# The attention of eight batches as straight code in place of a loop over six of them, in a fused layer of attention and experts

## The edit

The loop is gone: steps -2 to 64 are all written out for every engine, so that the step number, the batch and every wait's value are constants when the program is built. The branches that told a register from a constant fall away. With them go the `settle` calls in the attention, each of which put a semaphore increment that nobody waits for behind a wait on a register's value. The matmuls, the copies, their order on each engine and what they wait for stay. The loops of the experts stay as well.

```diff
-def attention_steps(eng):
-    for s in range(-2, NP + 1):
-        yield Step(s, s % NP, (s - 9) // NP)
-    with eng.Fori(0, B - 2) as b:
-        for j in range(NP):
-            yield Step(b * NP + (9 + j), (9 + j) % NP, b)
-    for s in range(UNITS - 7, UNITS + 1):
-        yield Step(s, s % NP, (s - 9) // NP)
+def attention_steps():
+    return [Step(s) for s in range(-2, UNITS + 1)]
...
-                for step in attention_steps(dve):
+                for step in attention_steps():
                     n, b = step.number, step.batch
...
                             wait(dve, s_scores, n * 4 + (q + 1))
-                            settle(dve, s_mark)
...
                     act.wait_ge(s_lnb[w], b + 1)
-                    settle(act, s_mark)
                     for i in range(TPB):
-                        last = a.activation(to[:, i, 0:C], tile(x, b, i) if not isinstance(b, int) else x[:, b * TPB + i, :],
+                        last = a.activation(to[:, i, 0:C], x[:, b * TPB + i, :],
```

More of the change, by code:

```diff
@@ L38, with __init__ @@
 class Step:
[L44 to L47, removed]
+    def __init__(self, number):
+        self.number = number
+        self.batch = (number - 9) // NP
+        self.stage = (number - 9) % NP
+        self.parity = number % 2
     def pair(self, offset):
-        return (self.phase + offset) % NP
+        return (self.number + offset) % NP
     def slot(self, offset):
-        return (self.phase + offset) % RAW
+        return (self.number + offset) % RAW
     def at(self, stage):
-        return self.stage == stage and (not isinstance(self.batch, int) or 0 <= self.batch < B - 1)
+        return self.stage == stage and 0 <= self.batch < B - 1
     def norm(self, stage):
-        return self.stage == stage and (not isinstance(self.batch, int) or 0 < self.batch + 2 < B)
-def attention_steps(eng):
-    for s in range(-2, NP + 1):
-        yield Step(s, s % NP, (s - 9) // NP)
-    with eng.Fori(0, B - 2) as b:
-        for j in range(NP):
-            yield Step(b * NP + (9 + j), (9 + j) % NP, b)
-    for s in range(UNITS - 7, UNITS + 1):
-        yield Step(s, s % NP, (s - 9) // NP)
+        return self.stage == stage and 0 < self.batch + 2 < B
+def attention_steps():
+    return [Step(s) for s in range(-2, UNITS + 1)]
 def has_unit(step, offset):
-    return not isinstance(step.number, int) or 0 <= step.number + offset < UNITS
+    return 0 <= step.number + offset < UNITS
 def has_tile(step, q, lag):
-    return not isinstance(step.number, int) or 0 <= 4 * step.number + q - lag < 4 * UNITS
+    return 0 <= 4 * step.number + q - lag < 4 * UNITS
 def projection_bank(n, i, bank_s, bank_m):
-    return bank_s[:, i // 2, i % 2, 0:QKV] if isinstance(n, int) and n < 0 else bank_m[:, 0:QKV]
+    return bank_s[:, i // 2, i % 2, 0:QKV] if n < 0 else bank_m[:, 0:QKV]
 def tiles_of(t, batch):
@@ L396, in _ @@
                        allow_small_or_imprecise_dtypes=True).then_inc(s_const, 1)
-                for step in attention_steps(pool):
+                for step in attention_steps():
                     n, b = step.number, step.batch
@@ L405, in _ @@
                         pool.wait_ge(s_rows, b + 1)
-                        settle(pool, s_mark)
                     if any(step.at(4 + i) for i in range(TPB)):
@@ L457, in row @@
                 def row(b, i):
-                    if isinstance(b, int):
-                        return x[:, b * TPB + i, :]
-                    return x[:, bass.ds(b * TPB + i, 1), :].rearrange("p a c -> p (a c)")
+                    return x[:, b * TPB + i, :]
                 dve.wait_ge(s_x, 16)
@@ L555, in place_tokens @@
                     for part, values in ((0, best[:, :, 0:TOPK].rearrange("p t k -> p k t")), (TOPK, rank[:, :, :])):
-                        last = v.tensor_copy(routed[:, part:part + TOPK, b * TPB:(b + 1) * TPB] if isinstance(b, int) else
-                                             routed[:, part:part + TOPK, bass.ds(b * TPB, TPB)], values)
+                        last = v.tensor_copy(routed[:, part:part + TOPK, b * TPB:(b + 1) * TPB], values)
                     last.then_inc(s_routed, 1)
@@ L605, in _ @@
                                         op=ALU.mult).then_inc(s_cos, 1)
-                    if isinstance(n, int) and n + 4 < NP:
+                    if n + 4 < NP:
                         split_weights(n + 4)
@@ L701, in normed_x2 @@
                     a.activation(xn2T[:, :, :], bank_m[:, :].rearrange("p (t k) -> p t k", k=P), ACT.Copy).then_inc(s_xn2T, 1)
-                for step in attention_steps(act):
+                for step in attention_steps():
                     n, par, b = step.number, step.parity, step.batch
@@ L831, in router @@
                     last.then_inc(s_router, 1)
-                for step in attention_steps(pe):
+                for step in attention_steps():
                     n, par, b = step.number, step.parity, step.batch
@@ L853, in project @@
                             return
-                        if i == 0 and isinstance(n, int) and n < 5:
+                        if i == 0 and n < 5:
                             pe.wait_ge(s_wlo, n + 3 if n < 4 else NP)
-                        if isinstance(n, int) and n == -2 and i == 0:
+                        if n == -2 and i == 0:
                             pe.wait_ge(s_xlo, 1)
-                        if isinstance(n, int) and n < 0:
+                        if n < 0:
                             wait(pe, s_raw, 4 * (n + 1) + i + 1 if n > -2 else 0)
```

## The program it belongs to

```python
x = x + attention(layernorm(x))   # qkv, q/k norm, rope, causal softmax, wo
x = x + experts(layernorm(x))     # router, top 2 of 16, capacity 640, gelu
```

## Where the time went without the edit

| what | value |
|---|---|
| time, median of 3 runs | 1161.36 us (1159.24 to 1163.41) |
| profiled execution, its own time | 1164.22 us |
| its span in the trace | 1162.3 us |
| TensorE busy | 1006.4 us, 87% of the span |
| VectorE busy | 787.5 us, 68% |
| ScalarE busy | 755.4 us, 65% |
| GpSimd busy | 721.8 us, 62% |
| output projections of batches 0 to 6 on TensorE | from 154.2 to 834.6 us |

### Its profile

How to read it: one execution, slowest core, us unless ns; L and a number is a source line. 1 busy time by engine, 2 the same in 40 slices (tenths; PEclk the granted TensorE clock), 3 DMA queues, 4 the chain that set the end, 5 groups by cost and what they waited for, 6 DMA issues and landing times. The chain is left out here.

```text
span 1162.3 us, 22115 instructions
## 1 busy us (share of the span) xinstructions
PE 1006.4 (87%) x6720; PEld 717.3 (62%) x6720; DVE 787.5 (68%) x2107; ACT 755.4 (65%) x1866; POOL 721.8 (62%) x548
## 2 busy tenths in 40 slices
PE   2889999998999999899989998999998726999960
PEld 2556676666665666566666666666765526889960
DVE  3688868875877688768867875888688423444325
ACT  4578868875887688768867885888687412434423
POOL 4666657784688568757875785678667230555560
PEclk9799999999999999999999999999999966999995
DMA  4920000000000000000000000000000001333317
GB/s 147 330 80 2 1 2 1 9 13 1 1 7 13 1 1 10 11 0 1 12 8 0 3 10 8 1 3 12 5 1 4 10 10 45 107 113 119 118 63 219
DMA packets 54041, 43.57 MB, mean 37 GB/s; under 512 B 5000, under 2 KB 48303, under 8 KB 53697
## 3 DMA queue, kind: packets, MB, share of 16 engines
q1 hardware_dynamic: 49344, 35.07, 9.9%
q0 software_dynamic: 4608, 7.62, 1.9%
HBM read 23.49 MB, written 21.05 MB: 38 GB/s over the span
## 5 line engine op out<-in xcount | busy, mean ns | idle before, releaser
L587 DVE CUSTOM_DVE_ANT_0 bank_s<-bank_s,hidden 128x128 f32<-128x128 f32 (+3 forms) x512 | 239.6, 513 | 142.0 <-PE bank_s L846 126.5
L709 ACT ACTIVATE prob<-bank_s,negm 128x128 f32<-128x128 f32 (+3 forms) x512 | 263.4, 523 | 16.2 <-DVE negm L587 16.0
L431 POOL TENSOR_TENSOR swp<-sc,sinw 128x512 f32<-128x512 f32 x128 | 163.7, 1299 | 99.5 <-DVE sc L647 99.4
L846 PE MATMUL bank_s<-qkT 64*128 64x128 f32 (+3 forms) x1024 | 208.9, 485 | 0.7 <-ACT prob L709 0.7
L889 PE MATMUL bank_t<-ident,prob 128*128 128x128 f32 x1280 | 191.5, 281 | 18.9 <-DVE probT L565 16.8
L732 ACT ACTIVATE raw<-bank_m 128x384 f32<-128x384 f32 x248 | 121.3, 489 | 109.3 <-PE bank_m L868 100.0
L420 POOL TENSOR_TENSOR rstd<-ssv,half 128x16 f32<-128x16 f32 x64 | 186.6, 2916 | 5.0
L413 POOL TENSOR_TENSOR rot<-rot,swp 128x1024 f32<-128x1024 f32 x64 | 153.6, 2400 | 51.5 <-DVE rot L603 50.5
L889 PEld LDWEIGHTS bank_t<-ident,prob 128*128 128x128 f32 x1280 | 145.2, 142 | 53.9 <-DVE probT L565 36.2
L910 PE MATMUL bank_o<-probT,raw 128*64 128x512 f32 (+3 forms) x1024 | 152.0, 438 | 9.0 <-DVE taken L537 5.9
L1129 POOL DMA_INDIRECT results<-ye,goal x80 | 78.2, 978 | 95.3 <-DVE ye L1204 75.5
(11 more groups left out here) (128 smaller groups left out, 1742.1 us busy)
## 6 DMA issues: line engine op xcount, KB each, us to landing
w<-in_w SPq DMA_DIRECT2D x32, 256.0 KB, 3.0
packed<-empty SPq DMA_DIRECT2D x10, 516.0 KB, 5.9
xe<-packed SPq DMA_DIRECT2D x16, 322.5 KB, 4.0
results<-empty SPq DMA_DIRECT2D x8, 512.0 KB, 6.9
rows<-results SPq DMA_DIRECT2D x16, 256.0 KB, 3.5
x<-in_x SPq DMA_DIRECT2D x8, 256.0 KB, 2.8
out<-rows SPq DMA_DIRECT2D x8, 256.0 KB, 3.3
wqkv<-in_wqkv SPq DMA_DIRECT2D x1, 1536.0 KB, 8.0
```

Source lines behind the costliest of these rows:

```text
L431: last = g.tensor_tensor(out=dst[:, :, :, lo:lo + D // 2], in0=src[:, :, :, hi:hi + D // 2], in1=tab[:, :, None, lo:lo + D // 2].to_broadc ...
L587: v.tensor_tensor_reduce(out=bank_s[:, q % 2, h, 0:(q + 1) * P], in0=bank_s[:, q % 2, h, 0:(q + 1) * P], in1=hidden[:, T - (q + 1) * P:T], ...
L709: return a.activation(prob_tile(h, q), bank_s[:, q % 2, h, 0:(q + 1) * P], ACT.Exp, scale=-1.0, bias=negm[:, q, h:h + 1], accum_out=psums[ ...
L846: last = t.matmul(bank_s[:, q % 2, h, 0:keys], qkT[D * h:D * h + D, par, 0, q * P:keys], qkT[D * h:D * h + D, par, 1, 0:keys], start=True, ...
```

## A guess before measuring

The prediction took TensorE to set the attention's pace, losing time only at the loop's turns: five at 4 us each make 20 us, so 1161.4 - 20 = 1141 us, range 1136 to 1147, with chance 0.94 of faster.

## Measured

The edit saved 2.3% of the run time.

The changed kernel takes 1133.84 us (median of 4 runs, 1132.66 to 1136.09), the kernel before 1161.11 us in the same comparison: 27.3 us less, a ratio of 0.9766 with a 95% interval of 0.9748 to 0.9783.

A forecast was written before the change was run, and what follows sets the result against it.

The forecast's parts named there:

- nothing is to be won within a step: Attention steps: a plain step takes 12.09 us in the loop and 12.07 in the straight part, so no gain there.
- TensorE sets the pace and only its idle time at the turns counts: Attention: TensorE busy 101.33 of 104 us written out, 97.60 with a turn; the change wins only what turns take.
- five turns cost 20 us: Loop of six attention passes: five branches back delay TensorE 4 us each, 20 us in all.
- two turns, at 3.0 and 5.0 us: Turn at about 372 us costs TensorE 3.0 us; the one before, with the granted clock falling, about 5.0.
- a sum of straight steps: Check on the turns: 108.8 us a batch, six 653 us, against 673 us between first and last projection.
- entering and leaving the loop costs nothing: Loop entry and exit: no gap like a turn's, as VectorE runs through at 152 and at 825 us.
- fetching ever new instructions might cost 0.5 us a step: Strongest opposing way: 48 steps each wait 0.5 us for instructions, adding 24 us for 1165; chance of slower 0.03.
- all of it reaches the end: The whole 20 us lies on TensorE's path, so the experts behind the attention start as much earlier.

## Afterwards

### Why the prediction was too small: right about the turns, wrong about the steps

**The main cause of the 27.3 us is the five turns back of the loop, and VectorE's turn above all.** A turn is the branch from the end of a pass of eight steps to its start. In the kernel before, the five steps that follow a turn are 22.9 us longer in all than the same step without one; after, none is. With the loop on VectorE alone the kernel took 1167.41 us and the five turns 27.3 us (the same number as the gain by chance); with only VectorE written out it took 1149.53 us and they cost 7.0 us. The two do not add up to 22.9, as both delays fall into the same few microseconds of a step. With two turns in place of five it took 1153.09 us, and the two cost 9.7 us.

**The step that failed is that nothing is to be won within a step: it was put at 0 and measured 8.0 us, the largest part of the miss.** The prediction compared a plain step of the loop (12.09 us) with one of the written-out end (12.07 us) and found them alike. But the written-out part called `settle` too, the semaphore increment that nobody waits for, so it was no control for the whole change. With `settle` gone the written-out step became shorter as well, 11.94 us. A plain step of the loop went to 11.87 us, and with `settle` alone put back, which took 1142.29 us, to 12.03. So `settle` costs 6.6 us over the 63 steps, and what the constants bring within the steps is 1.4 us.

The way of the 6.6 us: a plain step is a ring of scores on TensorE, VectorE's maximum and its copies and products, GpSimd's rotary products, TensorE's transposes of them and the next scores. VectorE's first maximum of the step's last scores begins 1.32 us behind their matmul with the added increment and 1.18 us without, and that wait lies on the ring. With only VectorE written out and `settle` left in, it stays at 1.33 us, so VectorE's constants do not shorten it.

The plain steps, three of each eight, hold 2.9 us of the 6.6. In the steps with the second layer norm, the router and the counts, which hold 2.7 us, GpSimd's result is there 0.4 to 2.5 us before TensorE takes it; there TensorE waits for the maximum on a shorter way: at the router and the counts of the first batch its first transposes of the step start 0.06 us after the copy that VectorE makes right behind the maximum.

The 1.4 us fit TensorE's wait for GpSimd's rotary result: TensorE starts 0.13 us after it ends in the three kernels in which TensorE loops, and 0.05 to 0.06 us in the three in which it has constants. They are not VectorE's: a plain step takes 12.02 us with the loop on VectorE alone and 12.09 with only VectorE written out. That these two gaps are all of the 6.6 and the 1.4 us was not tried one by one.

**That TensorE sets the pace and only its idle time at the turns counts: right at the turns, wrong as a whole.** Before, TensorE waited five times for VectorE's copy of the probabilities (9.9 us) and five times for ScalarE's copy (6.1 us). Both are gone after. But the prediction read a stretch in which TensorE is busy for 101.33 of 104 us as one that has no more to give, and the same matmuls then fitted into shorter steps.

**That five turns cost 20 us: the size was off, they cost 22.9 us.** The prediction had read two turns, at 3.0 and 5.0 us, and took the mean of 4 as confirmed by a sum of straight steps, 108.8 us for a batch. That sum was 0.4 us too long: read from the trace, with 18.98 us for the first step that has an output projection and no turn ahead of it, the steps of a batch add up to 108.4 us. Six batches make that 2.4 us, taken from the turns. Read step by step the turns cost 5.38, 3.46, 5.25, 3.79 and 5.05 us. Three of the five are the dear kind, behind which the granted clock fell to 1.2 GHz for 3.4 us; these cost 1.6 us more than the other two (5.23 against 3.63 on average).

Against the forecast of 20 us less, the profiled executions thus show 2.9 us more at the turns, 8.0 within the steps and 1.4 at the start, and 4.4 given back at the end: 27.9 us in all, where the medians of all runs are 27.3 apart.

**That entering and leaving the loop costs nothing: right.** The first step with an output projection is 18.98 us long before and in the straight code with `settle`, and the one right behind the loop 18.97.

**That fetching ever new instructions might cost 0.5 us a step: it did not happen.** Between 150 and 830 us TensorE's matmuls show no idle time after whose cause the profile doesn't name, although the q8 queue moved 36 packets of instructions there in place of 7. They land while the engine works.

What VectorE does at a turn shows in the instructions that its sequencer, the part that reads the program, handles by itself. In the kernel before, for the second turn:

```profile
L70 DVEq COMPARE_BRANCH  x1: 62/62/62, 372.3 to 372.3; - x1
L70 DVEq FUSED_REGOPS  x1: 85/85/85, 375.2 to 375.2; - x1
...
L108 DVEq EVENT_SEMAPHORE  x1: 21/21/21, 375.3 to 375.3; - x1
```

The branch is done at 372.4 us, 2.8 us pass until the register operation that opens the pass (0.085 us), the wait for the scores follows at 375.3, and then 2.3 us pass until the first maximum at 377.56, though the scores were written at 372.3. VectorE's last product from before the branch ends at 374.1 us; from there it is idle. So the work on registers is not what takes the time. Instructions were being fetched meanwhile, as the queue line for 373.0 to 379.2 us shows:

```profile
q14 instruction: 4, 0.03, 1.6%
```

These packets are not all VectorE's, as ScalarE turns at the same time. With the loop on VectorE alone the two standstills are there too (372.0 to 375.0 and 375.1 to 377.42 us), and 2 packets start between 372.0 and 377.4 us. The Trainium skill, Runtime: NRT & Kernel Launch, section "Instruction fetch mechanics", says that a taken branch to a place outside the two blocks held makes the engine wait until that block has been fetched. The trace agrees in that the packets come at the turns and the engine stands still around them; that the fetch and not something else of the branch takes the time was not tried. The same section of the Trainium skill gives TensorE the larger store of instructions; here TensorE passed a turn of eight steps without a gap and stood for 2.85 us at one of sixteen.

**That all of it reaches the end: not quite.** The attention got 30.9 us shorter in the profiled executions, the start 1.4 us, and 4.4 us were given back behind the last scores. About half of this lies in the last steps, in which the pipeline runs empty: 23.0 us from the last scores to the last output projection, against 20.6 before. There the clock fell for 6.8 us after the change and did not before; these windows of the profile after show it:

```profile
885.00:890.00 5.00, 2.70 (x16) 2.12 (x18) 1.96 (x4) 1.14 (x3) 0.00 (x0) 0.73 0.00 0
890.00:895.00 5.00, 4.85 (x20) 2.02 (x17) 0.00 (x0) 0.11 (x1) 0.00 (x0) 0.59 0.00 0
```

All four other kernels that were run, the slower one among them, have such a fall there too, and take 22.9 to 23.2 us for that stretch. Why the kernel before was spared stays open, as there is one profile of it. The other half lies in the experts, whose code is the same: they took from 195.6 to 201.1 us in six profiles, with no order by what was changed.

### What to carry to other kernels

Price a loop by its turns, step by step: compare each step that follows a turn with the same step without one, count the turns with a fall of the clock apart, and look at every engine's turn, as the one that restarts last sets the delay; writing out the other engines alone won nothing here. Before calling a written-out part of a kernel a control for the rest, check that it lacks everything that the change removes: here it had the same extra increments behind its waits. In a ring of short waits between engines 0.14 us at one wait came to 6.6 us over 63 steps, though TensorE, the busiest engine, hardly shows as idle in them.

### What the runs showed of the hardware that was not expected

- VectorE's turn alone costs TensorE more (27.3 us for five, with the other engines written out) than the turns of all engines at once (22.9 us). With all engines looping, TensorE idles in two pieces of 1.1 to 1.3 and 1.7 to 2.2 us, and the clock falls behind three turns; with one piece of 3.3 to 3.5 us it falls behind all five.
- VectorE's turn is two standstills, 2.8 us behind the branch and 2.3 us in the straight code two instructions later; the register operation between them takes 0.085 us.
- TensorE's turn is free with a pass of eight steps and takes 2.85 and 2.99 us with sixteen.
- An increment that nobody waits for, put between a wait and the instruction that needs it, delayed that instruction by 0.14 us on VectorE (1.32 us behind the scores matmul in place of 1.18).
